# An expert-choice threshold search that settles two bits a round instead of one

### Which function is being tuned?

```python
h = xf @ W_router + b_router
Sm = jax.nn.softmax(h, axis=-1)
G_ek, idx_ek = jax.lax.top_k(Sm.T, k)          # k = bs * C_CAP // E = 371
tokens = xf[idx_ek]
up = jnp.einsum('gjkh,ghf->gjkf', tok_g, W_up) + b_up[:, None, None, :]
act = jax.nn.silu(up).reshape(E, k, D_FF)
Eout = jnp.einsum('ekf,efh->ekh', act, W_down) + b_down[:, None, :]
y = y.at[idx_ek.reshape(-1)].add((G_ek[..., None] * Eout).reshape(-1, H))
```

### Which lines change?

A round now settles two bits, a digit of base 4, by trying three candidates at once. VectorE compares all 768 keys with candidates one and two and writes ones and zeros (`tried_hits[0]`, `tried_hits[1]`, no accumulator); ScalarE writes the signs for the third (`tried_hits[2]`). TensorE loads each 128-column tile of these hits as weights and multiplies it with the eight columns of `same_expert` (or `half_expert`): six tiles by three candidates, and one matmul of constants for the offset of the signs (`add_hits`). The sums by key column, 128 by 24, are copied to SBUF (`take_counts`: VectorE alone, ScalarE beside), one matmul with a matrix of ones adds them over the partitions (`add_all`), and VectorE turns the 24 totals into the digit (`next_digit`). The search has 7 + 8 rounds instead of 14 + 16, the count between the halves is gone (keys above the threshold's high half get a low half of 65535 instead), loops become straight code, and eight small `own_digit` constants and a few more are made by GpSimd.

```diff
-    DVE_ALONE, DVE_BESIDE = 480, 288
+    TRIED, KEY_TILES = 3, KEYS // 128
+    HIGH_ROUNDS, LOW_ROUNDS = HIGH_BITS // 2, LOW_BITS // 2
...
-        ROUNDS_OF = [[0, 0, 5, 5, 5, 6, 6, 5], [4] * EG, [4] * EG]
+        TURNS_OF = [[0, 0, 2, 2, 3, 3, 3, 3], [2] * EG, [2] * EG]
...
+                eng.memset(every_key[:, :], 1.0).then_inc(S["consts_pool"], 1)
+                for i in range(TRIED):
+                    eng.memset(ladder[:, i:i + 1], float(i + 1)).then_inc(S["consts_pool"], 1)
+                for k in range(LOW_ROUNDS):
+                    eng.tensor_scalar(own_digit[:, k, :].rearrange("p (i e) -> p i e", e=EG),
+                                      same_expert[:, 0:EG].unsqueeze(1).to_broadcast([128, TRIED, EG]), float(4 ** k), None, ALU.mult
+                                      ).then_inc(S["consts_pool"], 1)
...
+            def add_hits(r):
+                for i in range(TRIED):
+                    if i < TRIED - 1:
+                        need(eng, "hits_done", r.done * (TRIED - 1) + i + 1)
+                    else:
+                        eng.matmul(p_bykey[:, i * EG:(i + 1) * EG], every_key[:, :], half_keys[:, :], start=True, stop=False,
+                                   skip_group_check=True)
+                        need(eng, "signs_done", r.done + 1)
+                    for k in range(KEY_TILES):
+                        mm = eng.matmul(p_bykey[:, i * EG:(i + 1) * EG], tried_hits[i][:, k * 128:(k + 1) * 128],
+                                        (same_expert if i < TRIED - 1 else half_expert)[:, 0:EG],
+                                        start=(k == 0 and i < TRIED - 1), stop=(k == KEY_TILES - 1), skip_group_check=True)
+                mm.then_inc(S["bykey_ps"], 1)
+            def add_all(r):
+                need(eng, "bykey_sb", r.done + 1)
+                eng.matmul(p_total, every_key[:, :], by_key[:, :], start=True, stop=True, skip_group_check=True
+                           ).then_inc(S["total_ps"], 1)
...
+            def third_signs(r):
+                need(eng, "third_done", r.done + 1)
+                need(eng, "bykey_ps", r.done)
+                eng.activation(tried_hits[2], r.keys(), ACT.Sign, scale=-1.0, bias=third[:, :]).then_inc(S["signs_done"], 1)
...
+            def try_three(r):
+                need(eng, "search_step", r.steps(0))
+                need(eng, "bykey_ps", r.done)
+                need(eng, "signs_done", r.done)
+                eng.tensor_tensor(third[:, :], ahead[:, TRIED - 1:TRIED], gained[:, :], ALU.add).then_inc(S["third_done"], 1)
+                for i in range(TRIED - 1):
+                    eng.tensor_scalar(tried_hits[i], r.keys(), ahead[:, i:i + 1], gained[:, 0:1], ALU.subtract, ALU.is_ge
+                                      ).then_inc(S["hits_done"], 1)
+                eng.tensor_tensor(base[:, :], base[:, :], gained[:, :], ALU.add).then_inc(S["search_step"], 1)
...
+                eng.scalar_tensor_tensor(out=ahead[:, :], in0=ladder[:, :], scalar=r.unit / 4, in1=base[:, :].to_broadcast([128, TRIED]),
+                                         op0=ALU.mult, op1=ALU.add).then_inc(S["search_step"], 1)
+            def take_counts(r):
+                need(eng, "bykey_ps", r.done + 1)
+                eng.tensor_copy(by_key[:, :], p_bykey).then_inc(S["bykey_sb"], 1)
+            def next_digit(r):
+                need(eng, "total_ps", r.done + 1)
+                eng.scalar_tensor_tensor(out=digits[:, :], in0=p_total, scalar=float(CAP), in1=own_digit[:, r.power, :],
+                                         op0=ALU.is_ge, op1=ALU.mult, accum_out=gained[:, 0:1]).then_inc(S["search_step"], 1)
```

More of the change, by code:

```diff
@@ L56, in audio_tower_kernel @@
     with ctx:
-        ctx.enter_context(nc.allow_low_precision(reason="the search's counts are whole numbers up to 2048, exact in float16"))
+        ctx.enter_context(nc.allow_low_precision(reason="the search's counts are whole numbers up to 96, exact in float16"))
         def sb(name, shape, dt=f32):
@@ L1383, in whole_thresholds @@
-                eng.wait_ge(S[steps], before + 7)
                 eng.tensor_copy(thr_wide[:, :], thr_bits[0:EG, 0:1].bitcast(f32).to_broadcast([EG, C])).then_inc(S[steps], 1)
@@ new lines, in _ @@
+            start_half(0, 0, HIGH_ROUNDS)
+            for n in range(ROUNDS):
+                r = Round(0, n)
+                if n == HIGH_ROUNDS:
+                    end_half(Round(0, n - 1))
+                    eng.wait_ge(S["low_done"], 2)
+                    low_of_tied(0)
+                try_three(r)
+                take_counts(r)
+                next_digit(r)
+            end_half(r)
+            whole_thresholds(0)
+            def part2(stage, what, e):
+                if stage == "Q" and what != "end":
+                    turn = Turn(e, int(what[-1]))
+                    r = turn.round
+                    if what[:-1] == "try" and turn.between:
+                        end_half(Round(turn.group, HIGH_ROUNDS - 1))
+                        low_of_tied(turn.group)
+                    if what[:-1] == "try" and r:
+                        if r.n == 0:
+                            if r.group == 1:
+                                eng.wait_ge(S["rest_done"], 12)
+                            start_half(r.group, 0, HIGH_ROUNDS)
+                        try_three(r)
+                    if what[:-1] == "digit" and r:
+                        next_digit(r)
```

304 lines of the change are left out of this document (114 added, 190 removed), and 7 rows, old and new, of the table ORDER2.

### Where does the old version spend its time?

One profiled execution on the slowest core, in us unless ns is written; L12 is line 12 of the kernel. 1 busy time (PEld: TensorE's weight loads), 2 busy tenths in 40 slices (PEclk: granted clock), 3 DMA queues, 4 the chain that ended last, 5 costly groups with the idle time before them and its releaser, 6 DMA issues.

```text
span 954.1 us, 22044 instructions
## 1 busy us (share of the span) xinstructions
PE 758.0 (79%) x6870; PEld 576.0 (60%) x6870; DVE 648.5 (68%) x2380; ACT 530.1 (56%) x1221; POOL 410.0 (43%) x460
## 2 busy tenths in 40 slices
PE   4999999999999999999983112778788777876762
PEld 4687778877788777887752001545565555555551
DVE  4568888888888888889873775676666666632310
ACT  2667677776777767777654352554445454532220
POOL 6162332123321233212322002375677777778774
PEclk9999999999999999999997555685787878788877
DMA  3002120211102111021211102143344344444432
GB/s 113 2 2 64 44 64 23 63 54 49 60 23 62 48 56 53 29 62 42 62 39 38 21 0 71 39 72 60 65 73 83 70 72 74 82 75 75 85 42 21
DMA packets 70492, 50.85 MB, mean 53 GB/s; under 512 B 10240, under 2 KB 66816, under 8 KB 70432
## 3 DMA queue, kind: packets, MB, share of 16 engines
q1 hardware_dynamic: 50976, 36.37, 13.1%
q0 software_dynamic: 19456, 13.74, 10.3%
HBM read 29.84 MB, written 20.23 MB: 52 GB/s over the span
## 4 chain that ended last, share of the span: by engine, by line
PE 53%; DVE 14%; issue 12%; POOL 9%; DMA 6%; ACT 4%; DVEq 1%; POOLq 0%; SPq 0%; ACTq 0%
PE pa L843 7%; PE po L1027 7%; DMA f<-token_rows,idx 6%; PE pa L868 5%; PE scores L897 4%; POOL out_dram L613 4%; PE pst L910 3%; POOL f L603 3%; PE po L934 3%; PE po L925 2%; PE pa L875 2%; PE pc L952 2%; PE pa L1019 2%; PE pa L858 2%; PE pa L845 2%
## 5 line engine op out<-in xcount | busy, mean ns | idle before, releaser
L613 POOL DMA_INDIRECT out_dram<-tqk,idx x96 | 154.1, 1605 | 70.0 <-DVE tqk L1486 36.4
L603 POOL DMA_INDIRECT f<-token_rows,idx x96 | 96.2, 1002 | 46.3 <-issue 35.5
L1027 PE MATMUL po<-qb 114*128 114x128 f32 (+1 forms) x576 | 114.5, 353 | 1.9 <-ACT qb L786 1.8
L843 PE MATMUL pa<-wc,xT 128*128 128x128 f32 x768 | 103.4, 278 | 7.1 <-DMA wc<-in_L_tok_kernel_dram 6.0
L554 POOL TENSOR_TENSOR wnorm<-wnorm,expo 128x6 f32<-128x6 f32 x16 | 21.2, 1324 | 188.7 <-DVE wnorm L1126 175.8
L1027 PEld LDWEIGHTS po<-qb 114*128 114x128 f32 (+1 forms) x576 | 98.3, 251 | 3.2 <-issue 3.1
L843 PEld LDWEIGHTS pa<-wc,xT 128*128 128x128 f32 x768 | 95.1, 195 | 7.3 <-issue 7.3
L910 PE MATMUL pst<-sv,kt 128*128 128x136 f32 x352 | 76.8, 300 | 7.4 <-DVE state L1227 7.4
L980 PE MATMUL pc<-hits,same_expert 128*128 128x1 f16 x124 | 23.1, 186 | 66.5 <-DVE zsq L1332 58.6
L980 PEld LDWEIGHTS pc<-hits,same_expert 128*128 128x128 f16 x124 | 13.7, 110 | 98.6 <-DVE zsq L1332 84.7
L910 PEld LDWEIGHTS pst<-sv,kt 128*128 128x128 f32 x352 | 55.6, 191 | 25.5 <-DVE state L1227 15.5
(11 more groups left out here) (238 smaller groups left out, 1966.7 us busy)
## 6 DMA issues: line engine op xcount, KB each, us to landing
token_rows<-row SPq DMA_DIRECT2D x16, 480.0 KB, 3.0
xT<-in_x_cols_dram SPq DMA_DIRECT2D x17, 388.0 KB, 3.5
out_dram<-h SPq DMA_DIRECT2D x16, 384.0 KB, 3.1
spare<-in_L_ffn_W_up_dram SPq DMA_DIRECT2D x32, 170.5 KB
qb<-in_L_ffn_W_down_dram SPq DMA_DIRECT2D x32, 114.0 KB
xr<-in_x_rows_dram SPq DMA_DIRECT2D x17, 192.0 KB, 3.0
qb<-in_L_ffn_W_down_dram SPq DMA_DIRECT2D x32, 56.5 KB
f<-token_rows,idx POOLq DMA_INDIRECT x96
```

The lines of the kernel that those rows point to most:

```text
L603: eng.indirect_dma_start(out=xg[0:n, e.par, t, :], out_offset=None, in_=rows[:, :], in_offset=bass.IndirectOffsetOnAxis(ap=idx[0:n, e.slot ...
L613: eng.indirect_dma_start(out=out_rows, out_offset=bass.IndirectOffsetOnAxis(ap=idx[0:n, e.slot, t:t + 1], axis=0), in_=yw[0:n, e.par, t, : ...
L843: eng.matmul(dst, xT[:, b.par, a:a + C], wc[:, t, :], start=(t == 0), stop=False)
L1027: mm = eng.matmul(p_dn[0:n, t * D:(t + 1) * D], act[:, e.par, k, SLOT0[t]:SLOT0[t] + n], wdn[:, e.slot, k, :], start=(k == 0), stop=(k == 2))
```

### How long did it take before?

| what | value |
|---|---|
| median of 3 runs | 956.72 us (953.49 to 956.99) |
| the profiled execution's own time | 955.86 us |
| its span, first to last instruction | 954.1 us |
| busy: TensorE, VectorE, ScalarE, GpSimd | 758.0, 648.5, 530.1, 410.0 us |
| mean granted TensorE clock | 0.867 of full speed |

### What happened to the run time?

The edit saved 0.64% of the run time.

The changed kernel takes 948.74 us (median of 18 runs, 942.04 to 953.95), the kernel before beside it 954.99 (18 runs, 948.70 to 959.08). The ratio is 0.9936, with a 95% interval of 0.9916 to 0.9956: 0.6% faster, where 1.3% was forecast. The profiled execution spans 949.0 us, against 954.1.

What follows compares the result with a forecast made beforehand. Group 0's search alone was taken as pure latency, GpSimd's issues as the pace of the last three stages. 955.86 - 13.4 + 1.3 - 3.5 + 2 + 2 = 944.4, forecast as 944 us, range 934 to 958.

Steps and rivals of the forecast that it cites:

- The search alone: Group 0's search, with nothing beside it: 15 rounds of 2.34 us, 38.0 us instead of 51.43, a gain of 13.4.
- The comparisons' rate: VectorE's comparisons of 768 columns: 0.45 us each, from 0.15 for one column and 0.39 ns a column.
- The constants: GpSimd's additions ahead of `wnorm`: net loss of 1.3 us, bounds 0.3 and 2.0; products 0.15 to 0.22 each.
- The start and iterations 3 to 7: Expert part's start, a gain of 3.5 us (1 to 5), and group 0's iterations 4 to 7, a loss of 2.
- three links fewer: Expert part's start, iterations 2 and 3: two turns replace five rounds each, roughly 1 us a link, a gain of 3.5.
- the second term: Group 0's iterations 4 to 7: 53.4 us from 51.8, a loss of some 2 (gain of 6 to loss of 9).
- Groups 1 and 2: Two turns instead of four rounds an iteration, TensorE still under GpSimd's 10.3 us an expert: loss of 2 us, bounds 0 and 10.
- The other signs: First gather 12 us earlier, first scatter 15 us earlier, last three stages 82 to 85 us.
- the expert part gives it back: Rival, chance 0.16: long waits bring TensorE's low clock; iterations 4 to 7 lose 9, groups 1 and 2 lose 8; 957 us.
- VectorE's comparisons hold up GpSimd: Rival, chance 0.08: 90 comparisons without accumulator delay GpSimd's issues beside the experts, 40 us or half, 20; kernel at 964.
- The comparisons run at one element per cycle: Rival, chance 0.07: comparisons at 1.014 us, the stage alone gains 0, the start 1; kernel at 961 us.
- The high clock: Rival, chance 0.09: nineteen matmuls of a visit keep TensorE active, group 0's iterations go at 11.5 us or less; 936 us.

Runs made afterwards that it cites:

- the old rounds: Against the kernel before, the new search for group 0 alone, with the one-bit rounds kept beside the experts: 946.72 us, ratio 0.9903.
- The longer comparisons: The changed kernel with accumulating comparisons on VectorE in the searches beside the experts: 1004.94 us, ratio 1.0531 to the kernel before.
- the doubled matmuls: The changed kernel with each small matmul of a turn issued twice in the searches beside the experts: 962.36 us, ratio 1.0119 to the kernel before.
- the sum apart: The changed kernel with the sum over the keys in another PSUM bank than `cum`: 947.11 us, ratio 0.9931 to the kernel before.
- reach first: The changed kernel with VectorE's `reach`, the step ahead of `cum`, put ahead of an iteration's second try: 957.70 us, ratio 1.0033 to the kernel before.

### Why was the forecast right, and where it was off?

The direction held, and so did the mechanism of the search alone. The time of 944 missed by 4.7 us, and by 6.4 when both are set against the kernel before as measured beside it: half of the forecast gain is there. The range of 934 to 958 was wide enough to hold that. Step by step:

- **The search alone**: right, and 1.2 us too careful. 36.79 instead of 38.0. A round is 2.25 instead of 2.34; ScalarE starts 0.03 behind `third`, not 0.12, which alone is the 0.09. Signs of 0.936 (0.925 forecast), comparisons of 0.475 (0.45), small matmuls 0.026 apart, and 3.0 us for start, turn and end of the stage, as put.
- **The comparisons' rate**: 0.475 held, but by two errors that cancel. 384 columns take 0.373 and 768 take 0.475, so a column is 0.266 ns and the fixed part 0.27 us, not 0.39 and 0.15. The Trainium skill (VectorE: DVE Perf Modes, The perf-mode tier table) has four elements a cycle here, from which the prediction worked out 0.2 us of streaming for 768 columns; the two kernels' rows give 768 x 0.266 = 0.204. By that page the slope was to be had, by the row it was not.
- **The constants**: mis-sized. A product takes 0.33 us (2.61 for eight), not 0.15 to 0.22; the smallest two-input operation of the earlier trace rows has four columns, a product has 24. 2.5 us instead of 1.3, outside the bound of 2.0. The experiment that moved them confirms it: 3.1 us less from the second `wnorm` to the third.
- **The start and iterations 3 to 7**: -3.5 and +2 forecast, -1.5 together; -0.6 and -1.3 measured, -1.9 together. The split was wrong, and the sum right by luck. What held back the 3.5 of "three links fewer" is not shown. The working of the second term doesn't add up either: by its own figures the waits of an iteration come to 3.55 us at the high clock and 1.65 at the low one, not 3.9 and 2.1, and the four iterations to 52.2, not 53.4. They took 50.4 in this profile, and 53.0 in the one with the constants moved, whose code is the same there.
- **Groups 1 and 2**: the step that failed. "A loss of 2 us over 16 experts for collisions": it is 9.0, near the far bound of 10. That the new turns cause it is shown: with the old rounds it is gone. The reason given, that TensorE's additions stay under GpSimd's pace, is true of a mean and of an iteration at the high clock (9.83 us with two turns). An iteration at the low clock is not GpSimd's any more, and the loss is there. The longer comparisons show that a turn's length is largely exposed; neither the wait at `cum` nor the place of reach is the cause. How the 9.0 us divide between the eighteen matmuls of a turn, its waits and the clock that falls with them stays open, since the doubled matmuls came with other thresholds.
- **The last passes**: +3.0 in the profile, with a lower clock in that execution. The forecast had no such term, nor one for the last group and the end, -2.6 and -0.5. These three cancel, by luck: the forecast's own terms at their measured size give 955.86 - 14.6 + 2.5 - 1.9 + 9.0 = 950.9, and the profiled execution took 950.76. (The forecast's sum itself is 944.3, not 944.4.)
- **The other signs**: the first gather came 9.1 us earlier (12 forecast), the first scatter 9.7 (15): of the difference 3.0 is the last passes' and 1.2 the constants', less the 1.2 that the search gained beyond its forecast, and for the scatter 2.9 is the start's. The last three stages should have been 82 to 85 us and were 88.6, 86.5 and 79.8.
- **The rivals**: "the expert part gives it back" happened in groups 1 and 2, at 9.0 us against its 8, and not in iterations 4 to 7, where it saw the larger part. "VectorE's comparisons hold up GpSimd" happened at 1.6 to 2.3 us instead of 20. "The comparisons run at one element per cycle" did not: 0.475 us instead of 1.014. The Trainium skill (SBUF — State Buffer, Who interferes with whom) is right about the kind: the gathers' issues grew with the form without an accumulator and not with the other. A hold-up by the whole instruction shows in no mean here; the longest issue grew by 0.33 us in the changed kernel, and by 0.01 in three of the other seven. The high clock didn't hold in group 0 (0.75 over iterations 3 to 7, at 61.4 us); with the sum apart it was 0.82 and 0.79, at 57 to 58 us. The clock alone doesn't explain these: with reach first it was 0.83, at 62.3.

### What carries over to other kernels?

A shorter chain is worth its full length only where it stands alone; beside other work, count what each engine must issue in the iterations that are already slow, not in the mean. When one routine serves two places with different bounds, cost the change for each place apart, and let each keep the form that suits it: together with the constants moved and the sum in another bank, that was worth 15 us more here than the change as a whole. And look at which reader holds a PSUM bank before blaming the chain behind a matmul.

### What did the runs show of the hardware?

- Eight GpSimd products of 128x24 (16-bit in, 32-bit out) took 2.61 us back to back, and 3.42 one pass later.
- The 16-bit comparison with an accumulator over 768 columns took 1.010 us and 0.085 for the read, the one without 0.475, and 0.373 over 384 columns.
- The same code ran the stretch ahead of the search in 73.6 to 77.3 us, with the granted clock at 1.00, 0.89 or 0.66 in the same 15 us. A single profile can't weigh a change of 3 us in such a stretch.
- GpSimd's issues of the gathers took 1.011 to 1.028 us in the mean beside comparisons without an accumulator, and 1.002 to 1.004 in the kernels that have them beside one group at most.
- Iterations with three turns of the search took 12.3 to 14.4 us at a granted clock of 0.50 to 0.65, and 9.7 to 10.4 at 1.00.
